# One low part in eight of the transposed adjacency goes from VectorE to ScalarE and GpSimd

## The chip, the cores and the metric

The kernel runs on one core of one Trainium2 chip. The metric is device microseconds (us) of one execution. Three runs of the kernel before took 2596.46, 2604.17 and 2603.58 us; the median is 2603.58 us. A further execution was profiled: it took 2600.42 us, of which 2598.6 us lie between its first and last instruction (the span). Engines are named as the profile names them: PE is the matrix engine (TensorE), PEld its weight loads, DVE is VectorE, ACT is ScalarE, POOL is GpSimd, SP issues the DMAs.

## The reference, cut to what matters

Eight graphs of 2048 nodes with 64 channels and a dense 2048 x 2048 weighted adjacency `adj` each go through four graph layers, each with a layer norm before it and a residual around it:

```python
h = jnp.maximum(_layernorm(x, axis=-1), 0.0)
x = x + _L0_gnn_ref(h, adj, ...)   # symmetrized adjacency, degree-normalized
h = jnp.maximum(_layernorm(x, axis=-1), 0.0)
x = x + _L1_gnn_ref(h, adj, ...)   # masked attention: softmax over neighbours
h = jnp.maximum(_layernorm(x, axis=-1), 0.0)
x = x + _L2_gnn_ref(h, adj, ...)   # adj @ message, then a GRU
h = jnp.maximum(_layernorm(x, axis=-1), 0.0)
x = x + _L3_gnn_ref(h, adj, ...)   # Laplacian-like product over adj, batch norm over all graphs
```

Layers 1 to 3 need `adj` of a graph with its columns on the partitions, so each graph's matrix is read from HBM by rows and transposed on the chip.

## The kernel before, in words

The work has three parts. The first (to about 840 us) is layer 0 for all eight graphs. The second runs layers 1, 2 and 3 for one graph after the other, some 201 us for each. The third applies the batch norm and writes the result.

The transposed matrix of one graph stands in `mat` as two f16 numbers for each element: a high part (index 0) and a low part (index 1), the rest of the f32 value after the high part is taken away. `mat` holds one graph. Graph b+1 is brought in while layer 3 of graph b still multiplies with the old content; this is the load stage, and it occurs seven times (graph 0 is loaded earlier, without wide ring). A graph has 16 row blocks of 128 rows, each cut into four chunks of 128 x 512, so 64 chunks, numbered c = 0 to 63 (row block i = c // 4, piece k = c % 4).

In the load stage each chunk goes through four engines:

- SP loads the f32 rows by halves of a row block (512 KB, two chunks); `rows` holds two row blocks, so the load of a half starts when the transposes of the half four places earlier are done (`load_row`).
- PE transposes the chunk by four f32 matmuls into a PSUM bank (`a_chunk`, line 538) and then does eight matmuls of layer 3 of the old graph, for a quarter of the next row block (`block_part`, lines 554 and 556). Banks go round in a ring of three (`t_bank`: two banks of `tp` and one of `acc`), so the transposes of chunk c wait until the low part of chunk c-3 has been taken (semaphore `alo_done`).
- ACT copies the bank, scaled, to f16: the high part (`a_hi`, line 827).
- DVE computes scaled bank minus high part, to f16: the low part (`a_lo`, line 1222). This frees the bank.

Each engine takes its instructions strictly in the order in which they are written. Three other pieces of work are written between the chunks. DVE and ACT prepare the attention of graph b+1 in parts, after chunks 2, 4, 8, 12, 16 and 20 (`SETUP_AT`, function `setup` on both engines): after chunk 8, DVE waits for an exponential of ACT (line 855) and then does lines 1282, 1290, 1294, 1290, 1294; after chunk 12 ACT does line 860 twice and DVE line 1301 twice; after chunks 16 and 20 the same two things follow for the other half. After each chunk with c % 8 = 5 DVE adds up the result of two row blocks of layer 3 (`post`, line 1493). POOL squares the input of the batch norm once ahead of the stage (line 1029) and then, four times in a stage, scales and adds what `post` has left (lines 1035 and 1038).

In layer 0, POOL takes low parts as well: line 1017 subtracts an f16 high part from an f32 tile in SBUF. That is the form of instruction that the change adds to the load stage.

Of the kernel before, what the change touches and what calls it, by code (L numbers as in the profile page):

```python
# [15 lines left out]
ALU = mybir.AluOpType  # L16
ACT = mybir.ActivationFunctionType
# [6 lines left out]
P = 128  # L24
CB = 4
MAT_SCALE = 1024.0
# [45 lines left out]
def gnn_kernel(nc, x, adj, U, w_scale, L1W, L1a, W1, b1, W2, b2, W_ih, b_ih, W_hh, b_hh,  # L72
# [29 lines left out]
    with ctx:  # L102
# [3 lines left out]
        def sem(name):  # L106
            return ctx.enter_context(nc.semaphore(name))
# [114 lines left out]
        def t_bank(c, wide):  # L222
# [29 lines left out]
            sem(n) for n in ("kup_done", "y_scaled", "dh_done", "v0_hi", "v0_done", "y_done", "y_read", "x1_done"))  # L252
        ln0_step, h0_ready, deg_step, y_step, v_step, f_step = (
            sem(n) for n in ("ln0_step", "h0_ready", "deg_step", "y_step", "v_step", "f_step"))
        a2t_done, ahi_done, alo_done = (sem(n) for n in ("a2t_done", "ahi_done", "alo_done"))
        h_ready, ht_t, ht_cp, wh_mm, s1_mm, s1_cp, mx_in, mx_t, mx_r, mx_b = (sem(n) for n in (
            "h_ready", "ht_t", "ht_cp", "wh_mm", "s1_mm", "s1_cp", "mx_in", "mx_t", "mx_r", "mx_b"))
        nb_done, wh_read, hatt_ready, hs_hi, hs_lo, p_step = (sem(n) for n in (
# [18 lines left out]

        LN_AT = (13, 16, 19, 22, 27, 30)
        AHEAD = 2

        def known(b, k):

# [158 lines left out]
        def _(pe):  # L441
# [88 lines left out]
            def a_chunk(b, c, wide):  # L530
                i, k = c // NQ, c % NQ
                if k % 2 == 0:
                    pe.wait_ge(arow_in[2 * (i % 2) + k // 2], b * (16 * USES) + 16 * (i // 2 + 1))
                ring = 3 if wide else 2
                if c >= ring:
                    pe.wait_ge(alo_done, b * TCH + (c - ring + 1))
                for j in range(CB):
                    ins = pe.transpose(t_bank(c, wide)[:, j * P:(j + 1) * P],  # L538
                                       rows[:, i % 2, (CB * k + j) * P:(CB * k + j + 1) * P], ident[:, :])
                ins.then_inc(a2t_done, 1)  # L540
# [63 lines left out]
                    .then_inc(mx_b, 1)  # L604

            def layer1(b):
                pe.wait_ge(alo_done, b * TCH + TCH)
                pe.wait_ge(s1_cp, b * NQ + NQ)
                stay_warm(tp[:, 0, :], WARM[2])
                pe.wait_ge(b_ready, b * 2 + 2)  # L610
                pe.wait_ge(wh_read, b + 1)
                for q in range(NQ):
                    a = acc[q % 2]
                    if q >= 2:
                        pe.wait_ge(acc_read, b * (2 * NQ) + (q - 1))
                    for bank in range(3):

                        pe.matmul(a[:, bank, 0:3 * 2 * D], zeros16[:, :],
                                  vec_d[:, 0:3, :].rearrange("p i c -> p (i c)"),
                                  start=True, stop=False, skip_group_check=True)  # L620
                    for j in range(NB):
                        g = q * NB + j
                        if g % 2 == 0:
                            pe.wait_ge(pm_done, b * PAIRS + (g // 2 + 1))
                        if g == 0:
                            pe.wait_ge(vm_done, b + 1)
                        for i in range(CB):
                            for m, v, s in ((pos_b, vec1, i), (pos_b, vec, CB + i), (nb_b, vec_d, CB + i)):
                                ins = pe.matmul(a[:, s // 3, (s % 3) * 2 * D:(s % 3 + 1) * 2 * D],  # L629
                                                m[:, g % (2 * RING), i * P:(i + 1) * P], v[:, j, :], start=False,  # L630
                                                stop=(j == NB - 1), skip_group_check=True)
                        if g % 2 == 1:
                            ins.then_inc(g_used, 1)
                    pe.matmul(a[:, 2, 2 * 2 * D:3 * 2 * D], zeros16[:, :], vec_d[:, 0, :], start=False, stop=True,
                              skip_group_check=True).then_inc(acc_done, 1)

            def layer2(b, follow):
                pe.wait_ge(acc_read, b * (2 * NQ) + (NQ - 1))
                stay_warm(acc[0][:, 0, :], WARM[0])
                h_transposed(b, 2)  # L640
                for c in range(NQ):
                    pe.wait_ge(ht_cp, b * 4 + 2 + (c // 2 + 1))
                    split_product(acc[0][0:C, c, :] if c < 2 else acc[1][0:C, 0, :] if c == 2 else tp[0:C, 0, :],
                                  hT[:, c * 512:(c + 1) * 512], w1_hi, w1_lo, False).then_inc(m1_mm, 1)
                for c in range(NQ):
                    pe.wait_ge(m1_cp, b * NQ + (c + 1))
                    for i in range(CB * c, CB * c + CB):
                        ins = pe.matmul(m_ps[:, i, :], m1T[0:C, i * P:(i + 1) * P], w2s[:, :], start=True, stop=True)
                    if c % 2 == 1:
                        ins.then_inc(m_mm, 1)  # L650
                pe.wait_ge(v_ready, b * 4 + 2)
                for q in range(NQ):
                    if q >= 2:
                        pe.wait_ge(acc_read, b * (2 * NQ) + NQ + (q - 1))
                    for i in range(CB):
                        ins = vec_part(acc[q % 2][:, i // 2, :], (i % 2) * 2 * D, CB * q + i, range(NB))
                        if i == CB - 1:
                            ins.then_inc(acc_done, 1)
                        if q >= 1 and i == 1:
                            cat_transposed(b, q - 1)  # L660
                        if q >= 1 and i == 2:
                            gates(b, q - 1)
                            if follow and q == NQ - 1:
                                pe.wait_ge(acc_read, b * (2 * NQ) + NQ + (NQ - 1))
                                h_transposed(b + 1, 1)
                pe.wait_ge(pre_done, b * NQ + NQ - 1)
                stay_warm(y_ps, WARM[4])
                cat_transposed(b, NQ - 1)
                stay_warm(y_ps, WARM[5])
                gates(b, NQ - 1)  # L670
                if follow:
                    wh_product(b + 1)
                pe.wait_ge(pre_done, b * NQ + NQ)
                if follow:
                    s_products(b + 1)
# [100 lines left out]
        def _(act):  # L776
# [47 lines left out]
            def a_hi(b, c, wide):  # L824
                i, k = c // NQ, c % NQ
                act.wait_ge(a2t_done, b * TCH + (c + 1))
                act.activation(mat[:, CB * k:CB * k + CB, i, 0, :],  # L827
                               t_bank(c, wide).rearrange("p (j c) -> p j c", c=P), ACT.Copy,
                               scale=MAT_SCALE).then_inc(ahi_done, 1)

            for c in range(TCH):
                a_hi(0, c, False)
# [28 lines left out]
                                       ACT.Copy).then_inc(bw_hi, 1)  # L861

            def layer1(b):
                for g in range(TCH):
                    q, j = g // NB, g % NB
                    if g % 2 == 0 and g >= 2 * RING:
                        act.wait_ge(g_used, b * PAIRS + (g // 2 - RING + 1))
                    act.activation(large_b[:, g % (2 * RING), :], s1row[:, q * 512:(q + 1) * 512], ACT.Relu,  # L868
                                   bias=s2st[:, j:j + 1], scale=STEEP).then_inc(pos_done, 1)
                    if q >= 1 and j == 5:  # L870
                        weigh(b, q - 1)
                    if q >= 1 and j == 9:
                        elu(b, q - 1)
                weigh(b, NQ - 1)
                elu(b, NQ - 1)
# [110 lines left out]
        def _(pool):  # L986
# [13 lines left out]
            def y_add(b, q):  # L1000

                pool.wait_ge(y_read, b * NQ + (q + 1))
                if q == 0:
# [5 lines left out]
                pool.tensor_tensor(xt[:, CB * q:CB * q + CB, :], xt[:, CB * q:CB * q + CB, :], yq[:, :, :],  # L1009
                                   ALU.add).then_inc(x1_done, 1)  # L1010

            def k_batch(b, last):
                for ck, (n, k) in enumerate(chunks):
                    m0, m1 = CB * k, min(CB * k + CB, n + 1)

                    pool.wait_ge(khi_done, b * NCH + (ck + 1))
                    pool.tensor_tensor(mat[:, n, m0:m1, 1, :],  # L1017
                                       k_f32_b[:, ck % 2, 0:(m1 - m0) * P].rearrange("p (i c) -> p i c", c=P),
                                       mat[:, n, m0:m1, 0, :], ALU.subtract).then_inc(klo_done, 1)
                    if last is not None and ck in Y_POST:  # L1020
                        y_add(last, Y_POST.index(ck))
# [5 lines left out]
            for b in range(0, B):  # L1027
                pool.wait_ge(x3_ready, b * 2 + 2)
                pool.tensor_tensor(h_sq, h, h, ALU.mult).then_inc(sq_done, 1)  # L1029
                for q in range(NQ):  # L1030

                    if q == 0:
                        pool.wait_ge(bn_done, b + 1)
                    pool.wait_ge(l3_read, b * (NB // 2) + (2 * q + 2))
# [11 lines left out]
        def _(dve):  # L1046
# [171 lines left out]

            def a_lo(b, c, wide):
                i, k = c // NQ, c % NQ  # L1220
                dve.wait_ge(ahi_done, b * TCH + (c + 1))
                dve.scalar_tensor_tensor(out=mat[:, CB * k:CB * k + CB, i, 1, :],  # L1222
                                         in0=t_bank(c, wide).rearrange("p (j c) -> p j c", c=P), scalar=MAT_SCALE,
# [372 lines left out]
```

## Time and profile before

| what | us |
|---|---|
| median of three runs | 2603.58 |
| the profiled execution | 2600.42 |
| its span | 2598.6 |
| PE busy | 2243.3 (86%) |
| DVE busy | 1904.7 (73%) |
| ACT busy | 1459.5 (56%) |
| POOL busy | 491.3 (19%), nearly all of it before 840 us |
| first load stage with the wide ring | 61.1 (1094.20 to 1155.30) |

The share of busy time is a mean over stages with different limits. What counts for the change is which wait ends last inside the load stage, so the rows further down are taken from one of the seven, from 1094.2 us on.

### The profile page before, as it was taken

How to read it: one execution, taken by the hardware profiler on the slowest of the kernel's cores; microseconds unless marked ns; L12 is line 12 of the kernel's file. 1: busy time of each engine (PE TensorE's matmuls, PEld its weight loads, DVE VectorE, ACT ScalarE, POOL GpSimd, SP SyncE). 2: the span in 40 equal slices, each digit the busy share in tenths (PEclk: the TensorE clock that was granted, in tenths of full speed). 3: DMA queues.
4: the chain of work that ended last, by engine and by line, in shares of the span. 5: the costliest groups of instructions: out<-in, count | busy, mean ns of one | idle time of the engine just before them, and what ended most of it. 6: DMA issues, size and time to landing. Idle time of an engine off the chain costs nothing. (4 is left out here: it accounts for less than half of the span.)

```text
span 2598.6 us, 64835 instructions
## 1 busy us (share of the span) xinstructions
PE 2243.3 (86%) x26865; PEld 1800.6 (69%) x26865; DVE 1904.7 (73%) x4276; ACT 1459.5 (56%) x2842; POOL 491.3 (19%) x472
## 2 busy tenths in 40 slices
PE   5787787887877869989989989999999999999978
PEld 3466565665665747777787688788778678778758
DVE  5786776876866656887787688688688688688454
ACT  3766766766767545366266267257258258248204
POOL 2455554644644000000000000000000000000010
PEclk9697787887887969899899899899999989989986
DMA  5666665665665710160170160071062052052015
GB/s 173 187 204 189 193 193 176 200 197 175 207 184 160 228 41 2 63 230 2 40 254 2 34 228 34 26 230 40 18 210 68 18 193 85 18 167 87 2 59 155
DMA packets 210070, 323.01 MB, mean 124 GB/s; under 512 B 63346, under 2 KB 137202, under 8 KB 209778
## 3 DMA queue, kind: packets, MB, share of 16 engines
q1 hardware_dynamic: 209778, 318.88, 39.0%
q8 instruction: 213, 3.49, 0.6%
q14 instruction: 79, 0.65, 0.1%
HBM read 301.99 MB, written 16.84 MB: 123 GB/s over the span
## 5 line engine op out<-in xcount | busy, mean ns | idle before, releaser
L554 PE MATMUL acc<-vec,mat 128*128 128x130 f16 x4096 | 439.5, 225 | 30.6 <-DVE vec L1401 23.3
L1017 POOL TENSOR_TENSOR mat<-scr,mat 128x512 f16<-128x512 f32 (+3 forms) x320 | 370.1, 1162 | 403.6 <-ACT mat L791 403.6
L556 PE MATMUL acc<-vec,mat 128*128 128x65 f16 x4096 | 426.2, 196 | 0.0
L554 PEld LDWEIGHTS acc<-vec,mat 128*128 128x128 f16 x4096 | 381.2, 100 | 35.4 <-DVE vec L1401 24.7
L556 PEld LDWEIGHTS acc<-vec,mat 128*128 128x128 f16 x4096 | 372.8, 100 | 5.8
L629 PE MATMUL acc<-cat,scr 128*128 128x130 f16 x2048 | 356.1, 220 | 15.4 <-DVE scr L1328 15.4
L629 PE MATMUL acc<-vec,scr 128*128 128x130 f16 x2048 | 355.6, 221 | 0.0
L629 PE MATMUL acc<-vec_d,cols 128*128 128x130 f16 x2048 | 355.4, 220 | 0.0
L868 ACT ACTIVATE scr<-cols,s2st 128x512 bf16<-128x512 f32 x512 | 328.2, 714 | 9.2 <-PE acc L629 7.8
L827 ACT ACTIVATE mat<-tp 128x512 f16<-128x512 f32 x365 | 216.3, 597 | 166.4 <-PE tp L538 165.8
L1222 DVE SCALAR_TENSOR_TENSOR mat<-tp,mat 128x512 f16<-128x512 f32 x365 | 248.3, 688 | 69.8 <-ACT mat L827 53.1
L1146 DVE SCALAR_TENSOR_TENSOR scr<-scr 128x512 f32<-128x512 f32 (+3 forms) x320 | 244.0, 762 | 58.8 <-POOL mat L1017 57.5
L791 ACT ACTIVATE mat<-scr 128x512 f16<-128x512 f32 (+3 forms) x320 | 186.4, 583 | 177.8 <-DVE scr L1146 151.0
L1135 DVE TENSOR_TENSOR scr<-rows,tp 128x512 f32<-128x512 f32 (+3 forms) x320 | 193.9, 606 | 109.0 <-issue 52.5
L504 PE MATMUL acc<-vec,mat 128*128 128x128 f16 x2048 | 220.1, 230 | 59.9 <-DVE vec L1207 57.0
L472 PE MATMUL tp<-ident,cols 128*128 128x128 f32 x960 | 188.0, 318 | 86.2 <-DVE scr L1135 58.8
L799 ACT ACTIVATE mat<-acc 128x1024 f16<-128x1024 f16 (+3 forms) x288 | 261.8, 923 | 0.0
L538 PE MATMUL tp<-ident,rows 128*128 128x128 f32 x1460 | 231.5, 282 | 33.6 <-DVE mat L1222 20.9
L504 PEld LDWEIGHTS acc<-vec,mat 128*128 128x128 f16 x2048 | 195.1, 105 | 81.2 <-DVE vec L1207 58.9
L1029 POOL TENSOR_TENSOR yred<-cat 128x1024 f32<-128x1024 f32 x8 | 19.2, 2404 | 1086.2 <-DVE cat L1072 1086.2
L489 PE MATMUL acc<-ident,mat 128*128 128x128 f16 x1920 | 188.7, 249 | 33.0 <-ACT mat L799 31.8
L629 PEld LDWEIGHTS acc<-cat,scr 128*128 128x128 f16 x2048 | 199.4, 97 | 24.5 <-DVE scr L1328 20.3
(247 smaller groups left out, 4690.0 us busy)
## 6 DMA issues: line engine op xcount, KB each, us to landing
rows<-in_adj_dram SPq DMA_DIRECT2D x384, 512.0 KB, 4.8
cols<-in_adj_dram SPq DMA_DIRECT2D x96, 512.0 KB, 5.5
cols<-in_adj_dram SPq DMA_DIRECT2D x32, 384.0 KB, 4.5
rows<-in_adj_dram SPq DMA_DIRECT2D x32, 256.0 KB, 2.6
x_scratch<-xt SPq DMA_DIRECT2D x16, 512.0 KB, 3.1
v_scratch<-yred SPq DMA_DIRECT2D x8, 520.0 KB, 2.9
mat<-v_scratch SPq DMA_DIRECT2D x8, 520.0 KB, 6.3
cat<-in_x_dram SPq DMA_DIRECT2D x8, 512.0 KB, 4.4
```

The lines of the kernel that those rows point to most:

```text
L504: pe.matmul(y_ps[:, o:o + P], mat[:, j, i, 0, :], vec[:, j, 0:2 * C], start=(j == 0), stop=False, skip_group_check=True)
L538: ins = pe.transpose(t_bank(c, wide)[:, j * P:(j + 1) * P], rows[:, i % 2, (CB * k + j) * P:(CB * k + j + 1) * P], ident[:, :])
L554: pe.matmul(a[:, o:o + 2 * D], mat[:, j, i, 0, :], vec[:, j, :], start=(j == 0), stop=False, skip_group_check=True)
L556: ins = pe.matmul(a[:, o:o + D], mat[:, j, i, 1, :], vec[:, j, 0:D], start=False, stop=(j == NB - 1), skip_group_check=True)
L629: ins = pe.matmul(a[:, s // 3, (s % 3) * 2 * D:(s % 3 + 1) * 2 * D], m[:, g % (2 * RING), i * P:(i + 1) * P], v[:, j, :], start=False, sto ...
L799: act.activation(mat[:, m, first:CB * g + CB, :, :], k_ps[u % 3][:, 0:(CB * g + CB - first) * 2 * P].rearrange("p (n s c) -> p n s c", s=2 ...
L827: act.activation(mat[:, CB * k:CB * k + CB, i, 0, :], t_bank(c, wide).rearrange("p (j c) -> p j c", c=P), ACT.Copy, scale=MAT_SCALE).then_ ...
L868: act.activation(large_b[:, g % (2 * RING), :], s1row[:, q * 512:(q + 1) * 512], ACT.Relu, bias=s2st[:, j:j + 1], scale=STEEP).then_inc(po ...
L1017: pool.tensor_tensor(mat[:, n, m0:m1, 1, :], k_f32_b[:, ck % 2, 0:(m1 - m0) * P].rearrange("p (i c) -> p i c", c=P), mat[:, n, m0:m1, 0, : ...
L1135: dve.tensor_tensor(a_sum_b[:, ck % 2, 0:w], strip[:, (ck // 2) % SLOTS, n % 2, 0:w], tp[:, ck % 2, 0:w], ALU.add).then_inc(asum_done, 1)
L1146: dve.scalar_tensor_tensor(out=k_f32_b[:, ck % 2, 0:w], in0=a_sum_b[:, ck % 2, 0:w], scalar=0.5 * MAT_SCALE, in1=s_sig_b[:, ck % 2, 0:w], ...
L1222: dve.scalar_tensor_tensor(out=mat[:, CB * k:CB * k + CB, i, 1, :], in0=t_bank(c, wide).rearrange("p (j c) -> p j c", c=P), scalar=MAT_SCA ...
```

## The change

In the load stages (not for graph 0), chunks with c % 8 = 2, that is 2, 10, 18, 26, 34, 42, 50 and 58, no longer get their low part from DVE. ACT copies the PSUM bank a second time, scaled and as f32, to one of two buffers in `scr` (`a_f32`), directly behind the high part; this copy frees the bank (new semaphore `a32_done`). POOL then subtracts the high part from the f32 copy and writes the low part (new function `a_low`, semaphore `plo_done`). ACT waits before a third copy until POOL has finished with the buffer. On POOL the two subtractions of a quarter of the stage stand ahead of its lines 1035 and 1038 for that quarter. ACT waits for the last `plo_done` before layer 1 writes into `scr`, and PE before layer 2 uses the low parts. Parts of `setup` that follow a chunk keep their place.

```diff
+        a_f32 = scr[:, 0:1024].rearrange("p (s n) -> p s n", s=2)
+
+        def on_pool(b, c):
+
+            return b > 0 and c % 8 == 2
...
                 if c >= ring:
-                    pe.wait_ge(alo_done, b * TCH + (c - ring + 1))
+                    if on_pool(b, c - ring):
+                        pe.wait_ge(a32_done, low_count(b, c - ring, True))
+                    else:
+                        pe.wait_ge(alo_done, low_count(b, c - ring, False))
...
+                if on_pool(b, c):
+                    n = low_count(b, c, True)
+                    if n > 2:
+                        act.wait_ge(plo_done, n - 2)
+                    act.activation(a_f32[:, n % 2, :], t_bank(c, wide), ACT.Copy, scale=MAT_SCALE).then_inc(a32_done, 1)
...
             def layer1(b):
+                if b > 0:
+                    act.wait_ge(plo_done, low_count(b, TCH - 1, True))
...
+            def a_low(b, c):
+                i, k = c // NQ, c % NQ
+                n = low_count(b, c, True)
+                pool.wait_ge(a32_done, n)
+                pool.tensor_tensor(mat[:, CB * k:CB * k + CB, i, 1, :],
+                                   a_f32[:, n % 2, :].rearrange("p (j c) -> p j c", c=P),
+                                   mat[:, CB * k:CB * k + CB, i, 0, :], ALU.subtract).then_inc(plo_done, 1)
...
                 for q in range(NQ):
 
+                    if b + 1 < B:
+                        for c in range(NB * q, NB * q + NB):
+                            if on_pool(b + 1, c):
+                                a_low(b + 1, c)
                     if q == 0:
                         pool.wait_ge(bn_done, b + 1)
...
             def a_lo(b, c, wide):
                 i, k = c // NQ, c % NQ
+                if on_pool(b, c):
+                    return
                 dve.wait_ge(ahi_done, b * TCH + (c + 1))
```

Lines have moved: 1029, 1035, 1038 of before are 1064, 1074, 1077 after; 1222 is 1263; 1282, 1290, 1294, 1301 are 1323, 1331, 1335, 1342; 1493 is 1534. POOL in one load stage before:

```order
L1029 TENSOR_TENSOR yred<-cat 128x1024 [waits x3_ready]
L1035 TENSOR_TENSOR scr<-scr,st 128x260 [waits l3_read,bn_done]
L1038 TENSOR_TENSOR yred<-scr,cat 128x260 [waits v3_step]
L1035 TENSOR_TENSOR scr<-scr,st 128x260 [waits l3_read]
L1038 TENSOR_TENSOR yred<-scr,cat 128x260 [waits v3_step]
```

POOL in the same stage after, where line 1043 is the new subtraction:

```order
L1064 TENSOR_TENSOR yred<-cat 128x1024 [waits x3_ready]
L1043 TENSOR_TENSOR mat<-scr,mat 128x4x128 [waits a32_done] x2
L1074 TENSOR_TENSOR scr<-scr,st 128x260 [waits l3_read,bn_done]
L1077 TENSOR_TENSOR yred<-scr,cat 128x260 [waits v3_step]
L1043 TENSOR_TENSOR mat<-scr,mat 128x4x128 [waits a32_done] x2
L1074 TENSOR_TENSOR scr<-scr,st 128x260 [waits l3_read]
L1077 TENSOR_TENSOR yred<-scr,cat 128x260 [waits v3_step]
```

Chunks 2 and 10 now stand between line 1029 and the first line 1035, chunks 18 and 26 ahead of the second. DVE around chunk 8 before, from the low parts of chunks 6, 7 and 8 to those of 9, 10, 11 and 12:

```order
L1222 SCALAR_TENSOR_TENSOR mat<-tp,mat 128x4x128 [waits ahi_done] x2
L1222 SCALAR_TENSOR_TENSOR mat<-acc,mat 128x4x128 [waits ahi_done]
L1282 TENSOR_SCALAR coef<-coef 128x32 [waits coef_done]
L1290 TENSOR_TENSOR tmp<-acc,coef 128x8x64 [waits c_step]
L1294 TENSOR_SCALAR tmp<-coef 128x8
L1290 TENSOR_TENSOR tmp<-acc,coef 128x8x64
L1294 TENSOR_SCALAR tmp<-coef 128x8
L1222 SCALAR_TENSOR_TENSOR mat<-tp,mat 128x4x128 [waits ahi_done] x2
L1222 SCALAR_TENSOR_TENSOR mat<-acc,mat 128x4x128 [waits ahi_done]
L1222 SCALAR_TENSOR_TENSOR mat<-tp,mat 128x4x128 [waits ahi_done]
L1301 TENSOR_TENSOR cat<-tmp,cat 128x8x65 [waits bw_hi]
```

DVE at the same place after:

```order
L1263 SCALAR_TENSOR_TENSOR mat<-tp,mat 128x4x128 [waits ahi_done] x2
L1263 SCALAR_TENSOR_TENSOR mat<-acc,mat 128x4x128 [waits ahi_done]
L1323 TENSOR_SCALAR coef<-coef 128x32 [waits coef_done]
L1331 TENSOR_TENSOR tmp<-acc,coef 128x8x64 [waits c_step]
L1335 TENSOR_SCALAR tmp<-coef 128x8
L1331 TENSOR_TENSOR tmp<-acc,coef 128x8x64
L1335 TENSOR_SCALAR tmp<-coef 128x8
L1263 SCALAR_TENSOR_TENSOR mat<-tp,mat 128x4x128 [waits ahi_done]
L1263 SCALAR_TENSOR_TENSOR mat<-acc,mat 128x4x128 [waits ahi_done]
L1263 SCALAR_TENSOR_TENSOR mat<-tp,mat 128x4x128 [waits ahi_done]
L1342 TENSOR_TENSOR cat<-tmp,cat 128x8x65 [waits bw_hi]
```

One low part, that of chunk 10, is gone; it stood behind the low part of chunk 9, and the setup work ahead of chunk 9 is as it was.

## Rows read from the trace of the kernel before

**Rows 1.** Sums by stretch: us, PE, PEld, DVE, ACT, POOL busy, clock, DMA, GB/s.

```profile
1106.00:1121.00 15.00, 11.90 (x165) 11.38 (x166) 13.32 (x26) 9.45 (x18) 1.31 (x2) 1.00 0.74 238
1094.20:1155.30 61.10, 53.54 (x744) 51.04 (x741) 51.13 (x95) 39.79 (x70) 4.67 (x8) 1.00 0.73 242
```

**Rows 2.** Line 538 in that stage: PE idle before it, until (us, times).

```profile
  DMA rows<-in_adj_dram: 6.3, 10
...
  DVE mat L1222: 4.1, 4
```

**Rows 3.** Timeline of PE: start, length, instruction, [idle before, releaser]; chunks 12, 16, 20, 24.

```profile
1106.20 0.30 PE L538 MATMUL tp<-ident,rows 128*128 128x128 f32 x1 [1.22 <-DVE mat L1222]
...
1110.15 0.30 PE L538 MATMUL tp<-ident,rows 128*128 128x128 f32 x1 [0.52 <-DVE mat L1222]
...
1115.51 0.30 PE L538 MATMUL acc<-ident,rows 128*128 128x128 f32 x1 [1.87 <-DVE mat L1222]
...
1119.46 0.30 PE L538 MATMUL tp<-ident,rows 128*128 128x128 f32 x1 [0.51 <-DVE mat L1222]
```

**Rows 4.** Timeline of DVE, from the setup behind chunk 8 on.

```profile
1103.80 0.18 DVE L1282 TENSOR_SCALAR coef<-coef 128x32 f32<-128x32 f32 x1 [0.32 <-ACT coef L855]
...
1104.63 0.17 DVE L1294 TENSOR_SCALAR tmp<-coef 128x8 f32<-128x8 f32 x1
...
1105.30 0.16 DVE L1294 TENSOR_SCALAR tmp<-coef 128x8 f32<-128x8 f32 x1
1105.37 1.28 DVE L1222 SCALAR_TENSOR_TENSOR mat<-tp,mat 128x512 f16<-128x512 f32 x2
...
1107.49 0.69 DVE L1222 SCALAR_TENSOR_TENSOR mat<-tp,mat 128x512 f16<-128x512 f32 x1 [0.24 <-ACT mat L827]
...
1109.32 0.68 DVE L1222 SCALAR_TENSOR_TENSOR mat<-tp,mat 128x512 f16<-128x512 f32 x1
...
1114.67 0.69 DVE L1222 SCALAR_TENSOR_TENSOR mat<-acc,mat 128x512 f16<-128x512 f32 x1 [1.19 <-ACT mat L827]
...
1117.41 0.69 DVE L1301 TENSOR_TENSOR cat<-tmp,cat 128x520 f16<-128x520 f32 x1
```

**Rows 5.** Timeline of ACT: chunk 10, a queued pair, chunks 17 to 20.

```profile
1103.85 0.60 ACT L827 ACTIVATE mat<-tp 128x512 f16<-128x512 f32 x1
...
1108.42 0.58 ACT L827 ACTIVATE mat<-tp 128x512 f16<-128x512 f32 x1
1108.89 0.60 ACT L827 ACTIVATE mat<-acc 128x512 f16<-128x512 f32 x1
...
1114.54 1.08 ACT L827 ACTIVATE mat<-tp 128x512 f16<-128x512 f32 x2
1116.17 0.60 ACT L827 ACTIVATE mat<-acc 128x512 f16<-128x512 f32 x1 [0.56 <-PE acc L538]
```

**Rows 6.** Groups by line: a copy of a PSUM bank as f32.

```profile
L849 ACT ACTIVATE cols<-tp 128x512 f32<-128x512 f32 x24 | 14.3, 597 | 65.1 <-PE tp L580 65.1
```

**Rows 7.** Timeline of POOL and of DVE where a small DVE instruction meets POOL.

```profile
279.45 0.67 POOL L1017 TENSOR_TENSOR mat<-scr,mat 128x256 f16<-128x256 f32 x1 [1.17 <-ACT mat L791]
...
279.58 0.56 DVE L1061 TENSOR_SCALAR st<-st 128x8 f32<-128x8 f32 x1
...
1085.79 2.40 POOL L1029 TENSOR_TENSOR yred<-cat 128x1024 f32<-128x1024 f32 x1 [175.04 <-DVE cat L1072]
...
1086.36 1.87 DVE L1380 COPY tmp<-st 128x8 f32<-128x8 f32 x1
```

**Rows 8.** Timeline of POOL, two low parts of layer 0, and DVE at the first.

```profile
284.16 0.68 DVE L1146 SCALAR_TENSOR_TENSOR scr<-scr 128x512 f32<-128x512 f32 x1
...
284.19 1.67 POOL L1017 TENSOR_TENSOR mat<-scr,mat 128x512 f16<-128x512 f32 x1 [1.30 <-ACT mat L791]
...
315.34 1.15 POOL L1017 TENSOR_TENSOR mat<-scr,mat 128x512 f16<-128x512 f32 x1 [0.75 <-ACT mat L791]
```

**Rows 9.** Low parts of DVE in that stage: ns min/median/max.

```profile
L1222 DVE SCALAR_TENSOR_TENSOR mat<-tp,mat x43: 676/691/692, 1095.5 to 1155.5; 128x512 f16<-128x512 f32 x43
```

More of the change, by code:

```diff
@@ L254, in gnn_kernel @@
             sem(n) for n in ("ln0_step", "h0_ready", "deg_step", "y_step", "v_step", "f_step"))
-        a2t_done, ahi_done, alo_done = (sem(n) for n in ("a2t_done", "ahi_done", "alo_done"))
+        a2t_done, ahi_done, alo_done, a32_done, plo_done = (sem(n) for n in (
+            "a2t_done", "ahi_done", "alo_done", "a32_done", "plo_done"))
         h_ready, ht_t, ht_cp, wh_mm, s1_mm, s1_cp, mx_in, mx_t, mx_r, mx_b = (sem(n) for n in (
@@ L279, in gnn_kernel, with low_count @@
         AHEAD = 2
+        a_f32 = scr[:, 0:1024].rearrange("p (s n) -> p s n", s=2)
+        def on_pool(b, c):
+            return b > 0 and c % 8 == 2
+        def low_count(b, c, pool):
+            per = sum(on_pool(1, k) for k in range(TCH))
+            there = sum(on_pool(b, k) == pool for k in range(c + 1))
+            if pool:
+                return max(b - 1, 0) * per + there
+            return (TCH if b > 0 else 0) + max(b - 1, 0) * (TCH - per) + there
         def known(b, k):
@@ L606, in layer1 @@
             def layer1(b):
-                pe.wait_ge(alo_done, b * TCH + TCH)
+                pe.wait_ge(alo_done, low_count(b, TCH - 1, False))
                 pe.wait_ge(s1_cp, b * NQ + NQ)
@@ L651, in layer2 @@
                 pe.wait_ge(v_ready, b * 4 + 2)
+                if b > 0:
+                    pe.wait_ge(plo_done, low_count(b, TCH - 1, True))
                 for q in range(NQ):
@@ L863, in layer1 @@
             def layer1(b):
+                if b > 0:
+                    act.wait_ge(plo_done, low_count(b, TCH - 1, True))
                 for g in range(TCH):
```

## The prediction

> **What bounds the kernel now.** I read the page for the engines' shares first, then the sums by stretch for the load stage, then what PE waited for at its transposes, and last the timelines of PE, DVE, ACT and POOL around each of these waits. The change touches only the seven load stages, so only they are worked out. In the first of them PE is busy 53.5 of 61.1 us and DVE 51.1, at full clock [rows 1]. The reader is to see that both are near the edge, and that a share does not tell which of them decides. The waits do: PE idled 4.1 us for low parts of DVE in 4 places and 6.3 us for DMAs in 10 (some of that hidden by matmuls still running) [rows 2]. Everywhere else PE runs from chunk to chunk without a wait. The four places are the transposes of chunks 12, 16, 20 and 24, with 1.22, 0.52, 1.87 and 0.51 us [rows 3], all in the part where the attention of the next graph is set up between chunks. Since the bank ring is three, these four wait for the low parts of chunks 9, 13, 17 and 21. What these wait for, in turn, is the question of the whole case.
>
> **What is taken from DVE.** Eight low parts of 0.69 us [rows 9] for each stage, 5.5 us; times seven, 38.6 us of DVE time. That is not what PE gets. None of the removed chunks (2, 10, 18, 26, ...) is one for which PE waited, so a gain must come from a low part that starts earlier because one ahead of it is gone:
>
> - Chunk 9 (PE waits at 12): it starts at 1105.37, straight behind the setup instructions, whose first waited for ACT with DVE idle 0.32 us before [rows 4]. An idle DVE has no backlog, so taking chunk 2 away changes nothing. Chunk 10 stands behind chunk 9 (the pair of 1.28 us).
> - Chunk 13 (at 16): it starts at 1109.32 behind two instructions of line 1301, and they follow the low part of chunk 12, before which DVE idled 0.24 us for ACT, which had waited for PE's transposes of chunk 12 [rows 4].
> - Chunk 17 (at 20): DVE idled 1.19 us before it, for ACT [rows 4].
> - Chunk 21 (at 24): again behind two of line 1301, which begin at 1117.41 behind chunk 20 [rows 4]; that one waits for ACT, whose high part of chunk 20 at 1116.17 had waited 0.56 us for PE [rows 5]. Taking chunk 18 away does not reach it.
>
> So all four waits are chains from one transposition to the next, and the gain is 0 of the 38.6 us. Behind chunk 24 PE waits for DMAs; a half row is requested when PE has used another one, so nothing there is moved by DVE either.
>
> **What ACT gets.** Eight more copies for each stage. An f32 copy of a bank takes 0.597 us [rows 6], but a queued ACT instruction starts 0.47 us behind the one before (1108.42 and 1108.89 [rows 5]). ACT has 39.8 busy us of 61.1 [rows 1]. At chunk 10 the high part starts at 1103.85, so the copy runs from 1104.32 to 1104.92 and chunk 11's high part starts at 1104.8; DVE comes to the low part of 11 only behind that of 9, after 1105.9 [rows 4], so nobody sees it. At chunk 18 (1114.54) the copies shift chunk 19 by 0.47, to about 1115.5 to 1116.1; chunk 20 starts at 1116.17 as before [rows 5]. The bank is freed by the copy 0.47 + 0.60 = 1.07 us behind the start of the high part, sooner than by DVE (0.60 + 0.69). I take 0 for ACT. A chunk without waits takes PE (61.1 - 4.1 - 6.3) / 64 = 0.79 us [rows 1, 2], two queued ACT starts take 0.94, so chunk c+1 is at most 0.15 us late, and its bank is needed three chunks later. Without that cover it would be 7 x 8 x 0.15 = 8.4 us.
>
> **What POOL gets, and where it costs.** The subtraction is the form of line 1017: 1.15 us alone, 1.67 us when it begins while DVE is in an instruction with two SBUF inputs [rows 8]. POOL has 4.7 busy us in the stage [rows 1], so its own time is covered. What is not covered is DVE. Rows 7 show what a running POOL instruction does to a small DVE instruction between SBUF operands: a TENSOR_SCALAR of 8 columns issued at 279.58 under a POOL subtraction that ran to 280.12 ended at 280.14, and a COPY of 8 columns issued at 1086.36 under one that ran to 1088.19 ended at 1088.23 [rows 7]. Line 1294 takes 0.16 us for the same size [rows 4]; these took 0.56 and 1.87. They were held to the end of the POOL instruction and then 0.03 us more. DVE's low parts read PSUM and one SBUF tile, and keep 676 to 692 ns with POOL's eight instructions in the stage [rows 1, 9]: not held.
>
> Now the eight subtractions one by one. That of chunk 2 runs from about 1097.7 to 1098.8 and meets low parts only. That of chunk 18 runs to about 1116.9 and is over before line 1301 at 1117.41. Those from chunk 26 on meet low parts and line 1493, which reads PSUM. But that of chunk 10 begins about 0.1 us after the copy's end at 1104.92 (an estimate: from the end of DVE's low part of chunk 9, 1106.05, to PE's start at 1106.20 it is 0.15 [rows 3, 4]), so at 1105.0, and ends at 1106.15. DVE issues the second line 1294 of the setup at 1105.30, inside it. Held as in rows 7, it ends at 1106.18 instead of 1105.46: 0.72 us. Queued behind it stands the low part of chunk 9, and for that PE waits at chunk 12. The three later waits hang on chunk 12 by the chains above, and the DMAs behind them are requested by PE's progress, so the 0.72 us reach the end of the stage.
>
> The Trainium skill bears on this in "SBUF — State Buffer", section "Who interferes with whom": GpSimd shares one pair of ports with VectorE, exclusively and for a whole instruction, and copies and tensor_scalar instructions can fall under it while those with a single SBUF input outside the two-port modes do not. Rows 7 agree (ends within 0.04 us of POOL's end). Line 1294 under POOL is in no row, so by the rule the sum is the one below and by the barest reading of the rows it could be 0.
>
> **The sum.** 7 x (0 from DVE + 0 from ACT + 0.72 from the held line 1294) = 5.0 us. On the profiled execution, 2600.42, that gives 2605.5. That one lies 3.2 us under the median of the three runs; 2603.58 + 5.0 = 2608.6. I forecast 2608. The bounds of the unknown term: below, 0 if line 1294 is not held (2603.6); above, with 1.67 us for POOL's subtraction, 0.72 + 0.52 = 1.24 us, 8.7 us in all (2612.3). I take 1.15 because DVE is in line 1290 at 1105.0, which reads PSUM, and not in a two-input SBUF instruction.
>
> **Rivals.**
> 1. No hold: POOL starts after 1105.30 (over 0.3 us late), or line 1294, with its strided output, escapes. For it: such a meeting is in no row of line 1294. Against it: line 1380 writes the same columns of the same tile and was held. Time 2603.6.
> 2. A longer hold, the slower side: the subtraction of chunk 10 itself is held at its start by DVE and takes up to 1.67 us. Place: line 1294 ahead of chunk 9. Price 1.24 x 7 = 8.7 us, 2612.3. It counts as slower from a POOL time of about 1.55 us on, where the shift passes 7.8 / 7 = 1.11 us. For it: line 1290 is running when POOL starts, and it has an SBUF operand. Against it: low parts have one too and are not disturbed.
> 3. DVE's relief reaches PE: chunks 10 and 18 are in the setup part, where DVE is busy 13.3 of 15 us [rows 1]. If the low parts of chunks 9 to 21 were a backlog, each removal would bring forward what follows by 0.64 us (half of the pair's 1.28 in rows 4): 2 x 0.64 x 7 = 9.0 us, 2594.6. Against it: the idle time of DVE ahead of chunks 12 and 17, and ACT's wait for PE ahead of chunk 20.
>
> **How the numbers follow.** Less than 0.3%, 7.8 us, can't be told from no change. Forecast (5.0 us): 0.56, of which runs scattering by some 4 us (2596.46 to 2604.17) put 0.14 past 7.8 us. No hold: 0.16. Longer hold: 0.14, of it 0.10 past. Relief: 0.14, of it 0.10 past. Faster 0.10, slower 0.14 + 0.10 = 0.24, within 0.66. The range goes from 2598, which cuts off most of the relief, to 2614, past the longer hold.
>
> **What would show it.** In the profile after: line 1335 (1294 before) has two lengths, 0.16 us and, once in each load stage, about 0.9, ending 0.03 us behind the second subtraction of line 1043 in the stage on POOL. PE's wait at chunk 12 grows from 1.22 to about 1.9 us, those at 16, 20 and 24 stay. DVE is busy some 5 us less in a load stage, which is nevertheless about 0.7 us longer. Wrong, if line 1335 keeps 0.16 us everywhere, if PE's waits at 16, 20 or 24 shrink, or if the waits for DMAs move by more than a microsecond in the sum of a stage in one direction.

## The result, and the profile after

Median time after: 2616.79 us (2605.91 to 2617.55, 9 runs), beside 2597.47 us (2588.36 to 2604.17, 9 runs) for the kernel before in the same series. The ratio is 1.0058, 95% interval [1.0038, 1.0077]: slower by some 15 us (0.0058 x 2597), where the forecast had 5.0. The profiled executions took 2616.79 (span 2615.0) and 2600.42 us (span 2598.6). Four of the nine runs after took 2605.91 to 2611.62 us and five 2616.79 to 2617.55; the profiled one belongs to the five, and no profile shows what the four did otherwise.

Line numbers in the rows are those of each kernel's own file. PE's transposes are line 538 before and 556 after, the high part 827 and 847, the low part 1222 and 1263, the small setup instruction 1294 and 1335; in the experiments they can be a few lines further on.

The step that the forecast rests on is there as it was described. Timeline of DVE after, around the setup behind chunk 8 (start us, length, instruction):

```profile
1103.24 0.69 DVE L1331 TENSOR_TENSOR tmp<-acc,coef 128x512 f32<-128x512 f32 x1
1103.85 0.17 DVE L1335 TENSOR_SCALAR tmp<-coef 128x8 f32<-128x8 f32 x1
1103.92 0.68 DVE L1331 TENSOR_TENSOR tmp<-acc,coef 128x512 f32<-128x512 f32 x1
1104.52 0.90 DVE L1335 TENSOR_SCALAR tmp<-coef 128x8 f32<-128x8 f32 x1
1105.33 0.68 DVE L1263 SCALAR_TENSOR_TENSOR mat<-tp,mat 128x512 f16<-128x512 f32 x1
```

And POOL's subtractions of chunks 2, 10 and 18 in the same stage, with the idle time before each in brackets:

```profile
1096.91 1.16 POOL L1043 TENSOR_TENSOR mat<-scr,mat 128x512 f16<-128x512 f32 x1 [8.94 <-ACT scr L854]
1104.23 1.15 POOL L1043 TENSOR_TENSOR mat<-scr,mat 128x512 f16<-128x512 f32 x1 [6.16 <-ACT scr L854]
...
1116.58 1.16 POOL L1043 TENSOR_TENSOR mat<-scr,mat 128x512 f16<-128x512 f32 x1 [4.77 <-ACT scr L854]
```

POOL's second subtraction ends at 1104.23 + 1.15 = 1105.38, and the second line 1335, issued 0.86 us before that, ends at 1105.42. The first one took 0.17. (In [rows 4] both, as line 1294, took 0.16 to 0.17.) Over the whole run the line has these lengths (ns min/median/max); 7 of the 32 take 0.9 us, one in each load stage:

```profile
L1335 DVE TENSOR_SCALAR tmp<-coef x32: 165/166/899, 948.2 to 2336.3; 128x8 f32<-128x8 f32 x32
```

ACT's added copy (line 854) stands between the high parts of chunks 10 and 11, one start some 0.48 us behind the other, as in [rows 5], and lasts as long as the copy in [rows 6]:

```profile
1103.07 0.60 ACT L847 ACTIVATE mat<-tp 128x512 f16<-128x512 f32 x1
1103.56 0.59 ACT L854 ACTIVATE scr<-tp 128x512 f32<-128x512 f32 x1
1104.04 0.60 ACT L847 ACTIVATE mat<-acc 128x512 f16<-128x512 f32 x1
```

Now PE, whose waits decide. Its transposes of chunk 0, chunks 12 to 16 and chunks 20 to 24 (four matmuls in a row of the timeline; [idle before, releaser]), to be held against [rows 3]:

```profile
1093.44 0.63 PE L556 MATMUL tp<-ident,rows 128*128 128x128 f32 x4
...
1106.15 0.63 PE L556 MATMUL tp<-ident,rows 128*128 128x128 f32 x4 [1.95 <-DVE mat L1263]
...
1106.97 1.07 PE L556 MATMUL tp<-ident,rows 128*128 128x128 f32 x4
...
1108.50 1.09 PE L556 MATMUL acc<-ident,rows 128*128 128x128 f32 x4
...
1110.06 0.79 PE L556 MATMUL tp<-ident,rows 128*128 128x128 f32 x4
...
1111.04 0.63 PE L556 MATMUL tp<-ident,rows 128*128 128x128 f32 x4
...
1116.40 0.63 PE L556 MATMUL acc<-ident,rows 128*128 128x128 f32 x4 [1.93 <-DVE mat L1263]
...
1117.22 1.08 PE L556 MATMUL tp<-ident,rows 128*128 128x128 f32 x4
...
1118.77 1.10 PE L556 MATMUL tp<-ident,rows 128*128 128x128 f32 x4
...
1120.33 0.78 PE L556 MATMUL acc<-ident,rows 128*128 128x128 f32 x4
...
1121.30 0.63 PE L556 MATMUL tp<-ident,rows 128*128 128x128 f32 x4
```

The wait at chunk 12 grew from 1.22 to 1.95 us: the 0.73 that the held instruction costs. But a second thing follows, which the forecast had not: from 1106.97 on the same four matmuls take 1.07 to 1.09 us, and one chunk follows the next after 1.53 to 1.56 us, not after 0.82. It happens again behind chunk 20. The sums by stretch of the same stage say why (us, PE, PEld, DVE, ACT, POOL busy, granted clock, DMA share, GB/s):

```profile
1093.40:1107.00 13.60, 11.59 (x165) 11.09 (x163) 10.88 (x28) 8.26 (x16) 2.31 (x2) 1.00 0.69 211
1107.00:1110.40 3.40, 3.40 (x30) 3.28 (x27) 2.96 (x6) 2.55 (x5) 0.00 (x0) 0.50 0.57 186
1110.40:1117.20 6.80, 4.87 (x72) 4.68 (x71) 4.15 (x9) 4.56 (x9) 1.92 (x3) 1.00 0.73 243
1117.20:1120.70 3.50, 3.50 (x31) 3.38 (x28) 3.50 (x7) 1.66 (x3) 0.54 (x1) 0.51 0.44 125
1120.70:1157.00 36.30, 33.20 (x460) 31.55 (x458) 24.81 (x39) 25.56 (x45) 8.42 (x9) 1.00 0.76 253
1093.40:1157.00 63.60, 56.57 (x744) 53.98 (x741) 46.29 (x86) 42.58 (x76) 13.20 (x14) 0.95 0.71 233
```

Twice, for some 3.4 us each, the granted clock is 0.50, the 1.2 GHz level, and PE gets 30 matmuls done. The kernel before has full clock in the whole stage [rows 1], and behind its own wait at chunk 12 it does 48 in the same time:

```profile
1106.20:1109.60 3.40, 3.40 (x48) 3.23 (x48) 3.15 (x6) 2.74 (x6) 0.00 (x0) 1.00 0.77 254
```

A sum of the seven stages shows that the loss lies in this part. From PE's first transpose of chunk 0 to that of chunk 24 it is 25.24 us in each stage before, and 27.86 after (here 1121.30 - 1093.44), within 0.02 in all seven: 2.62 us more, 18.3 in seven stages. The way from chunk 24 to chunk 63 sums to 242.5 before and 243.0 after, and the pieces between the stages to 846.4 and 846.0; what lies ahead of the first stage and behind the last is 2.1 us shorter after. Against a spacing of 0.82 us, the 2.62 us are made up as follows: the wait at 12, +0.73; chunks 13 to 16, +1.62 by the slow clock less 0.68, by which the wait at 16, now gone, spread these chunks before (0.52 of it shows as idle time in [rows 3]), = +0.94; chunk 20, +0.05; chunks 21 to 24, +1.62 less 0.67 = +0.95 (differences of the other chunks, each under 0.1 us, take 0.05 back). What PE idles before line 556 in that stage, until (us, times), beside [rows 2]:

```profile
  DMA rows<-in_adj_dram: 7.0, 12
...
  DVE mat L1263: 4.2, 3
```

The three are the waits of 1.95 and 1.93 us at chunks 12 and 20 and one of 0.3 us of a weight load ahead of chunk 63; those at 16 and 24 are gone, since a slow PE comes too late to meet them. (This view counts idle time ahead of matmuls and of weight loads together.)

### The profile page after: what moved, and what is told of

Read it like the earlier page. It is cut to its first block and busy times, and to the rows that moved or that the text cites. A ratio compares the mean times of both kernels' runs of the same rounds, so it can differ in the third digit from the quotient of the medians.

```text
span 2615.0 us, 64898 instructions
## 1 busy us (share of the span) xinstructions
PE 2258.6 (86%) x26865; PEld 1817.2 (69%) x26865; DVE 1877.0 (72%) x4220; ACT 1482.3 (57%) x2898; POOL 556.6 (21%) x528
## 5 line engine op out<-in xcount | busy, mean ns | idle before, releaser
L572 PE MATMUL acc<-vec,mat 128*128 128x130 f16 x4096 | 450.0, 227 | 30.7 <-DVE vec L1442 23.3
L574 PE MATMUL acc<-vec,mat 128*128 128x65 f16 x4096 | 435.9, 198 | 0.0
L572 PEld LDWEIGHTS acc<-vec,mat 128*128 128x128 f16 x4096 | 388.8, 102 | 35.3 <-DVE vec L1442 24.6
L574 PEld LDWEIGHTS acc<-vec,mat 128*128 128x128 f16 x4096 | 379.1, 101 | 7.3
L1263 DVE SCALAR_TENSOR_TENSOR mat<-tp,mat 128x512 f16<-128x512 f32 x330 | 226.0, 690 | 104.6 <-ACT mat L847 92.9
L556 PE MATMUL tp<-ident,rows 128*128 128x128 f32 x1460 | 240.2, 290 | 31.1 <-DVE mat L1263 18.6
L519 PEld LDWEIGHTS acc<-vec,mat 128*128 128x128 f16 x2048 | 194.1, 104 | 81.0 <-DVE vec L1246 58.4
```

Of the source, the lines that this page charges most:

```text
L519: pe.matmul(y_ps[:, o:o + P], mat[:, j, i, 0, :], vec[:, j, 0:2 * C], start=(j == 0), stop=False, skip_group_check=True)
L556: ins = pe.transpose(t_bank(c, wide)[:, j * P:(j + 1) * P], rows[:, i % 2, (CB * k + j) * P:(CB * k + j + 1) * P], ident[:, :])
L572: pe.matmul(a[:, o:o + 2 * D], mat[:, j, i, 0, :], vec[:, j, :], start=(j == 0), stop=False, skip_group_check=True)
L574: ins = pe.matmul(a[:, o:o + D], mat[:, j, i, 1, :], vec[:, j, 0:D], start=False, stop=(j == NB - 1), skip_group_check=True)
```

## The experiments

Theory H: the one held instruction does it all. It makes PE wait 1.95 us at chunk 12, and behind a wait of that length the clock falls. Rivals: the amount of work added to ACT and POOL (49 copies and subtractions besides those of chunk 10) slows things; or POOL's port use disturbs more than that instruction; or PE's clock fell for another reason in that stage. "Setup part" below is the way from chunk 0 to chunk 24 in the profiled execution, summed over the seven stages: 176.7 us before, 195.0 after. It repeats within 0.05 us from stage to stage unless said otherwise, while the rest of an execution varies by some us; so it is the sharper measure. Ratios are against the kernel before on the same chip.

**Chunk 10 back on DVE.**

```diff
-            return b > 0 and c % 8 == 2
+            return b > 0 and c % 8 == 2 and c != 10
```

> The changed kernel with chunk 10 given back to DVE; the seven other chunks of each load stage stay on ACT and POOL. Theory (the subtraction of chunk 10 holds a small DVE instruction, PE's wait at chunk 12 grows by 0.73 us, and PE's clock then falls to half twice): line 1335 has 0.17 us everywhere, PE waits 1.22 us at chunk 12, chunks 0 to 24 take 25.2 us as before (27.86 changed), the clock stays at 1.00 in the load stages, and the time is that of before within 4 us. Rival (the extra ACT copies, or POOL's traffic as such, cost the time): seven eighths of the loss stay, some 15 us over before, and chunks 0 to 24 take over 27 us.

Measured: 2598.74 us, ratio 0.9994 [0.9979, 1.0009]; setup part 176.7. Line 1335 keeps its length everywhere:

```profile
L1335 DVE TENSOR_SCALAR tmp<-coef x32: 165/166/167, 947.0 to 2320.1; 128x8 f32<-128x8 f32 x32
```

and PE's wait at chunk 12 is that of before:

```profile
1105.10 0.63 PE L556 MATMUL tp<-ident,rows 128*128 128x128 f32 x4 [1.22 <-DVE mat L1263]
```

Seven of the eight moved chunks cost nothing, and give nothing: 7 x 7 x 0.69 = 34 us less of DVE leaves the time where it was.

**Only chunk 10 moved.**

```diff
-            return b > 0 and c % 8 == 2
+            return b > 0 and c == 10
```

> The changed kernel with chunk 10 alone on ACT and POOL. Theory: the whole loss with one eighth of the work, chunks 0 to 24 in 27.8 us, the clock at 0.50 twice in each load stage, 16 to 19 us over before. Rival (loss grows with the number of chunks moved): an eighth of the loss, 2 us.

Measured: 2610.31 us, ratio 1.0039 [1.0023, 1.0055]; setup part 195.0, the clock at 0.50 from 1107.4 and from 1117.6 for 3.4 us each. The setup part has the whole loss; the total is some 10 us over, not the 16 to 19 expected. In its profiled execution the way from chunk 24 to 63 and the pieces between the stages came out 3.4 and 3.7 us shorter than before. The other moved chunks may have a share in that difference, or it is scatter; this stays open.

**Chunk 10 on POOL, but behind the setup instruction.** POOL waits for the semaphore that the second line 1335 sets.

```diff
                 pool.wait_ge(a32_done, n)
+                if c == 10:
+                    pool.wait_ge(bw_ready, b * 4 + 2)
```

> The changed kernel with all eight chunks on POOL, and one more wait: POOL's subtraction of chunk 10 waits until DVE has done the two lines 1335 (semaphore bw_ready). Theory: the work is the same and the hold is gone: line 1335 0.17 us, PE's wait at chunk 12 1.22 us, chunks 0 to 24 in 25.2 us, clock 1.00, the time of before within 4 us. Rival (amount of work or traffic): 15 us over before as in the changed kernel.

Measured: 2600.82 us, ratio 1.0000 [0.9986, 1.0014]; setup part 176.7, no slow clock in it. The same eight subtractions are done, and only the one has moved:

```profile
1106.55 1.16 POOL L1045 TENSOR_TENSOR mat<-scr,mat 128x512 f16<-128x512 f32 x1 [6.76 <-DVE tmp L1337]
```

```profile
1106.24 0.17 DVE L1337 TENSOR_SCALAR tmp<-coef 128x8 f32<-128x8 f32 x1
```

With this the amount of work is ruled out as the cause, and so is a broader disturbance by POOL: the loss is a meeting of two instructions.

**The subtraction in two halves**, so that a shorter POOL instruction holds DVE.

```diff
-                pool.tensor_tensor(mat[:, CB * k:CB * k + CB, i, 1, :],
...
+                step = 2 if c == 10 else CB
+                for j in range(0, CB, step):
```

> The changed kernel with POOL's subtraction of chunk 10 cut into two of 256 columns (0.67 us each by the rows of layer 0). Theory: the small DVE instruction is held to the end of the first half only, so about 0.2 us instead of 0.73; PE's wait at chunk 12 about 1.45 us. If the clock falls only behind the longer wait, it stays at 1.00 and the time is 1 to 2 us over before (0.2 x 7). If any lengthening makes it fall, chunks 0 to 24 take some 27.3 us and the time is 14 us over. If DVE does not get in between the halves, it is held longer than with one instruction and the time is that of the changed kernel or more.

Measured: 2601.73 us, ratio 1.0004 [0.9989, 1.0018]; setup part 178.4. POOL's two halves:

```profile
1104.57 1.29 POOL L1046 TENSOR_TENSOR mat<-scr,mat 128x256 f16<-128x256 f32 x2 [6.16 <-ACT scr L854]
```

DVE is held to the end of the first half only (0.67 us long, so to 1105.24, and 0.03 us more), and PE waits 1.47 us:

```profile
1104.85 0.41 DVE L1339 TENSOR_SCALAR tmp<-coef 128x8 f32<-128x8 f32 x1
```

```profile
1106.00 0.63 PE L556 MATMUL tp<-ident,rows 128*128 128x128 f32 x4 [1.47 <-DVE mat L1267]
```

A hold of 0.25 us costs 0.25 in each stage, and the clock stays at full speed in all seven. So the loss isn't proportional to the hold: 0.25 costs 0.25, and 0.73 costs 2.62.

**PE kept busy in the wait**: eight idle matmuls ahead of chunk 12, that is products of zeros whose result nobody uses (`stay_warm`, a function of the kernel), into the free PSUM bank `y_ps`.

```diff
+                if wide and c == 12:
+                    stay_warm(y_ps, 8)
```

> The changed kernel with eight idle matmuls (zeros, 128x512, into a free PSUM bank) that PE does before it waits at chunk 12, some 1.7 of the 1.95 us of that wait. The hold stays. Theory (the loss is 0.73 us of wait and some 1.9 us of half clock behind it, for each stage): the clock stays at 1.00 behind chunk 12, chunk 12 is as late as in the changed kernel, and 0.95 us of each stage come back, 6 to 7 us. If the second fall, behind chunk 20, follows from the first, it goes too: chunks 0 to 24 in 26.0 us, the time 5 us over before. If it comes from the wait at chunk 20 by itself, it stays: 26.9 us and 12 us over before. Rival (the half clock is not from PE's idling): no change against the changed kernel.

Measured: 2603.22 us, ratio 1.0015 [1.0005, 1.0025]; setup part 182.1 (25.9 to 26.1 in a stage). The idle matmuls fill the wait, with the hold left in place:

```profile
1104.56 1.89 PE L593 MATMUL acc<-ident,zeros 128*128 128x512 f16 x8
1106.58 0.66 PE L558 MATMUL tp<-ident,rows 128*128 128x128 f32 x4
...
1115.92 0.63 PE L558 MATMUL acc<-ident,rows 128*128 128x128 f32 x4 [1.88 <-DVE mat L1265]
```

and both falls of the clock are gone, the second one too, ahead of which nothing was added:

```profile
1104.00:1110.40 6.40, 5.91 (x68) 4.50 (x66) 5.62 (x11) 4.28 (x9) 1.16 (x1) 1.00 0.71 220
1114.00:1121.00 7.00, 4.61 (x65) 4.40 (x64) 5.15 (x9) 5.37 (x10) 1.17 (x1) 1.00 0.70 226
```

This parts the loss: with the clock kept, the change costs 182.1 - 176.7 = 5.4 us, and the idle matmuls' own delay is in that.

**The same at chunk 20 as well.**

```diff
-                if wide and c == 12:
+                if wide and c in (12, 20):
```

> As the run with idle matmuls ahead of chunk 12, and eight more ahead of chunk 20. Theory: the clock is 1.00 in all of the load stage, chunks 0 to 24 take 25.24 + 0.73 = 26.0 us, the time is 5 us over before: what was forecast for the change without the clock. Rival (the half clock is not from PE's idling): 27.86 us and the time of the changed kernel.

Measured: 2603.79 us, ratio 1.0011 [1.0001, 1.0020]; setup part 181.0 (25.84 to 25.91 in a stage), clock 1.00 in the load stages. The matmuls at 20 fill the wait there (0.06 us is left of it) and give 1.1 us in the setup parts, nothing in the total that stands clear of the scatter.

**The wait without POOL and ACT**: the kernel before, with one more DVE instruction of 0.8 us ahead of the second line 1294.

```diff
+                        if b_wide and part == 3 and t == 1:
+                            dve.tensor_tensor(scr[:, 1024:1024 + 625], scr[:, 0:625], scr[:, 0:625], ALU.add)
                         dve.tensor_scalar(part_[:, :, C:D], w.unsqueeze(2), W_SCALE, None, ALU.mult).then_inc(bw_ready, 1)
```

> The kernel before, with nothing on POOL or ACT, and one more DVE instruction between the setup lines ahead of the low part of chunk 9: an addition of 625 f32 columns in scratch, about 0.72 us, whose result nobody uses. Theory (all that counts is how long PE waits at chunk 12): as in the changed kernel, wait 1.95 us, clock at half twice, chunks 0 to 24 in 27.8 us, 16 to 19 us over before. Rival (the fall of the clock needs the POOL or ACT work): chunks 0 to 24 in 26.0 us, 5 us over before.

Measured: 2616.65 us, ratio 1.0062 [1.0039, 1.0085]; setup part 194.9. The added instruction:

```profile
1103.71 0.80 DVE L1296 TENSOR_TENSOR scr<-scr 128x625 f32<-128x625 f32 x1
```

PE waits 1.93 us for it, and the two slow stretches follow:

```profile
1105.33 0.63 PE L538 MATMUL tp<-ident,rows 128*128 128x128 f32 x4 [1.93 <-DVE mat L1222]
```

```profile
1106.40:1109.80 3.40, 3.40 (x28) 3.28 (x27) 3.18 (x6) 2.32 (x5) 0.19 (x1) 0.50 0.57 171
1116.70:1120.10 3.40, 3.40 (x28) 3.28 (x26) 3.21 (x6) 1.35 (x3) 0.00 (x0) 0.50 0.54 171
```

No chunk is moved here, and the loss is that of the change, in place and size. What costs is the delay on DVE; the change's POOL instruction is one way to get it.

**The wait at chunk 20 shortened, in the kernel before**: ACT's two setup instructions behind chunk 16 (line 860) stand two chunks later. In the kernel before, the first of them waits for DVE's line 1294, and the high part of chunk 17 is queued behind both:

```profile
1112.84 0.65 ACT L860 ACTIVATE cat<-tmp 128x520 f16<-128x520 f32 x1 [1.44 <-DVE tmp L1294]
1113.51 0.65 ACT L860 ACTIVATE vec_d<-tmp 128x520 f16<-128x520 f32 x1
1114.06 0.57 ACT L827 ACTIVATE mat<-acc 128x512 f16<-128x512 f32 x1
```


```diff
-                        if c == SETUP_AT[4]:
+                        if c == SETUP_AT[4] + 2:
```

> The kernel before, with ACT's second pair of setup copies (line 860) done behind chunk 18 instead of behind chunk 16, so that the high parts of chunks 17 and 18 are not queued behind it. Theory (the load stage is decided by chains into PE's waits at chunks 12, 16, 20 and 24): the wait at chunk 20 falls from 1.87 to about 0.6 us, 1.3 us for each stage, 8 to 9 us less than before, with the clock at 1.00. Rival (the time comes back at the DMA waits behind chunk 24): chunks 0 to 24 shorter by 1.3 us, the stage not.

Measured: 2586.65 us, ratio 0.9946 [0.9932, 0.9961]; setup part 167.6, 1.29 us less in each stage. PE's wait at chunk 20 is 0.58, not 1.87 [rows 3]:

```profile
1114.70 0.63 PE L538 MATMUL acc<-ident,rows 128*128 128x128 f32 x4 [0.58 <-DVE mat L1222]
```

This wait is on the path that sets the end: shortened by 1.29 us, it gives 9.0 us in the setup parts of seven stages (the total fell by 13.8; in the profiled execution the ways from chunk 24 to 63 came out 3.9 us shorter than before and the pieces between the stages 5.6, which in the other kernels here scatter by as much, so where the rest comes from isn't settled).

**Chunks 9 and 10 moved, clear of the setup.** Low part 9 is the one PE waits for at 12. Here its bank is freed by ACT's f32 copy (behind the exponential of the setup), and POOL makes both subtractions only behind its first pass of lines 1035 and 1038 and the last line 1294 of the stage (numbers of before).

```diff
-            return b > 0 and c % 8 == 2
+            return b > 0 and c in (9, 10)
...
                         if c == SETUP_AT[2] + 1:
                             setup(b + 1, 0)
+                        a_copy(b + 1, c, True)
...
+                    if q == 0 and b + 1 < B:
+                        pool.wait_ge(bw_ready, (b + 1) * 4 + 4)
+                        for c in (9, 10):
+                            a_low(b + 1, c)
```

> The same means at another place: only chunks 9 and 10 get an f32 copy by ACT and a low part from POOL; ACT copies chunk 9 behind the exponential of the setup, and POOL subtracts both behind the first pair of lines 1074 and 1077 and behind all four bw_ready of DVE's setup, where DVE has no small instruction. Theory (a low part is worth something only where PE waits for it): no wait at chunk 12, since ACT frees the bank of chunk 9; the wait moves to chunk 14, shorter, and chunk 16 comes about 1.05 us sooner; chunks 0 to 24 in 24.2 us (25.24 before), clock 1.00, 7 us under before. Rival (what is won at 12 is lost again at 16, which waits for the setup lines): chunks 0 to 24 in 25.2 us, the time of before.

Measured: 2596.47 us, ratio 0.9984 [0.9969, 1.0000]; setup part 172.4. PE waits for no low part at chunk 12 any more, now and then for a DMA. The wait did not move to chunk 14, as expected, but the one at 16 grew a little, to 0.62 us in four of the stages, where it was 0.52; chunk 16 comes 1.1 us sooner in five of the seven, as expected. A stage's setup part takes 24.10 to 24.65 us in the first four and 25.04 to 25.31 in the last three. In those three a slow stretch came back behind chunk 20, with the wait at 20 as long (1.88 us) as in the others (1.74 to 1.93), and chunks 21 to 24 lose the same 1.62 us. So the expected clock of 1.00 and the 7 us came only in part: 4.3 us in the setup parts, and a total that doesn't stand clear of that of before. The fifth stage and, below it, the third, at and behind chunk 20:

```profile
1912.63 1.00 PE L556 MATMUL acc<-ident,rows 128*128 128x128 f32 x4 [1.88 <-DVE mat L1266]
1513.80 0.63 PE L556 MATMUL acc<-ident,rows 128*128 128x128 f32 x4 [1.93 <-DVE mat L1266]
...
1912.60:1916.00 3.40, 3.37 (x26) 3.27 (x27) 2.78 (x5) 1.33 (x3) 0.35 (x1) 0.52 0.37 141
1513.80:1517.20 3.40, 3.40 (x48) 3.23 (x48) 3.16 (x6) 2.18 (x5) 0.33 (x1) 1.00 0.59 192
```

**Both of the last two together.**

```diff
-            return b > 0 and c % 8 == 2
+            return b > 0 and c in (9, 10)
...
-                        if c == SETUP_AT[4]:
+                        if c == SETUP_AT[4] + 2:
```

> The run with chunks 9 and 10 placed, and ACT's second pair of setup copies behind chunk 18, as in the run that did this alone (23.95 us for chunks 0 to 24). Theory: both gains add, since the waits at 16 and 20 are links of one chain: 22.9 us, some 7 us under that run, 20 under before. Rival: the wait at 20 grows again because POOL's two subtractions now lie closer to the setup of the second half: over 23.5 us.

Measured: 2581.08 us, ratio 0.9918 [0.9891, 0.9946]; setup part 160.1 (22.8 to 23.1 in a stage). In the setup part PE waits for DVE 0.62 us at most, and the clock is 1.00; chunks 12, 16, 20 and 24 of the first stage:

```profile
1105.13 0.63 PE L556 MATMUL tp<-ident,rows 128*128 128x128 f32 x4
1106.63 0.63 PE L556 MATMUL tp<-ident,rows 128*128 128x128 f32 x4 [0.52 <-DVE mat L1266]
...
1110.70 0.63 PE L556 MATMUL acc<-ident,rows 128*128 128x128 f32 x4 [0.58 <-DVE mat L1266]
...
1114.65 0.63 PE L556 MATMUL tp<-ident,rows 128*128 128x128 f32 x4 [0.52 <-DVE mat L1266]
```

This one beats both kernels of the case: by the medians it is 18.8 us under the one before (2599.89), with two chunks moved in each stage, not eight. The setup part accounts for 16.6 of them.

## Why the prediction was right on the hold and wrong on what it costs

- **Relief of DVE, 0.** Right. DVE is 51.13 - 46.29 = 4.8 us less busy in the stage [rows 1], and with chunk 10 back in place the time is that of before (0.9994). The reading that settled it was DVE's idle time ahead of the chunks that PE waits for [rows 4]: what has idle time ahead of it is no backlog.
- **ACT's copies, 0.** Right. With all eight in place and only POOL's subtraction of chunk 10 put off, the setup part is that of before to 0.05 us.
- **The held instruction, 0.72 us in a stage.** Right: 0.73, ended 0.04 us behind POOL. POOL began at 1104.23, where the forecast had about 1105.0 in a stage that began 0.78 later (1094.22 for 1093.44); so the overlap is the one worked out. The Trainium skill's rule on the shared ports ("SBUF — State Buffer", "Who interferes with whom"), cited with the forecast, agrees for line 1335; rival 1, no hold, is out.
- **"The 0.72 us reach the end of the stage", and nothing else.** Here it failed. The sum took the longer wait at its own length and left out what it does to PE behind it: the clock stood in it as full, by the row of before [rows 1], and had no term and no rival. The term that it lacked is 1.89 us for each stage (0.94 + 0.95), 13.2 us for seven: the clock at its lower level behind chunk 12 and again behind chunk 20. The setup part came out 2.62 us longer in each stage, not 0.7. With the clock kept by idle matmuls the setup part costs 5.4 us and the whole kernel 1.0015 [1.0005, 1.0025], that is 3.9 us (1.3 to 6.5), which agrees with the 5.0 of the forecast. So the ends of the range were set from the length of the hold alone, and 2616.79 lies past the 2614 at its upper end; slower by more than 7.8 us, as it came out, had a chance of 0.24, for other reasons (runs that scatter, and a longer hold).
- **"Those at 16, 20 and 24 stay."** Half wrong: the wait at 20 stayed (1.93), those at 16 and 24 went. By the forecast's own sign a shrinking wait there shows it wrong. They shrank because PE came later, not because DVE was relieved.
- **A reading that changed nothing.** The 6.3 us for DMAs "in 10" places [rows 2] count waits of matmuls and of weight loads together; of the matmuls alone it is 2.8 us in 5. A chunk without waits takes 0.82 us, not the 0.79 worked out from it. The waits for DMAs moved by 0.7 us, less than the microsecond that was to show it wrong.
- **Rival 2, a longer hold.** It named the right place and the right side, but not the price: POOL took 1.15 us, not 1.67. The loss it priced at 8.7 us came to 18.3 by another way.

What the clock costs can be read from rows alone: four chunks behind the wait (13 to 16) lose 1.62 us, of which 0.68 would have been spent waiting at 16 anyway. By the Trainium skill ("TensorE: Matmul & The Clock Gate", "HAM oscillation — how this bites in real kernels") a stretch at the lower level costs half of its length; for 3.4 us that gives an estimate of 1.7, and the rows agree with 1.62. The same section tells of such falls behind longer waits for a DMA; here one came behind 1.95 us for a low part of DVE, and the measurement decides.

## What to carry to other kernels

Before costing a longer wait of PE at its own length, put a price on a fall of the clock behind it: here a wait that grew by 0.73 us cost over three times its growth. Full clock behind the waits that a kernel already has is no assurance, since here it was full behind 1.87 us at chunk 20 of the kernel before. Idle matmuls in the wait are a cheap trial. Moving work off a busy engine gave nothing here, where the waits for it are chains: find the instruction that PE waits for, and move that one, to a place where the receiving engine doesn't meet small instructions of the first. When a POOL instruction is added, list DVE's small instructions between SBUF operands that will be issued while it runs: each can be held until it ends, as line 1335 was.

## What the runs showed of the hardware

- PE's clock fell behind its wait at chunk 12 when that was 1.95 us (the change) or 1.93 (the added DVE instruction), in all seven stages, and not when it was 1.22 (before) or 1.47 (two halves). Lengths between 1.47 and 1.93 were not tried, nor what else has a part in it.
- The wait at chunk 20 is nearly the same in the kernel before (1.87), with the wait at 12 filled (1.88) and after (1.93), and the clock fell behind it only in the last. With the wait at 12 gone (chunks 9 and 10 moved) it fell in three stages of seven, behind 1.88 us, and not in the third stage, behind 1.93. So the length of one wait doesn't decide it alone. Filling the wait at 12 removed the second fall as well as the first, but what else sets it stays open.
